# Folded values of two batches from one product of 128 keys, in layers 2 and 3 of a four-layer gated cross-attention network

**Profiler page.** The page is one execution under the profiler, slowest core; times in us unless marked ns, Lnnn a source line. Parts: engine busy times, 40 slices in busy tenths (PEclk is TensorE's granted clock), DMA queues, the critical chain, the costliest instruction groups (busy, mean ns, idle before and its releaser), DMA issues. The chain is left out here.

```text
span 1163.4 us, 23798 instructions
## 1 busy us (share of the span) xinstructions
PE 1048.0 (90%) x7366; PEld 757.9 (65%) x7366; DVE 903.0 (78%) x2320; ACT 599.1 (51%) x1266; POOL 638.2 (55%) x952
## 2 busy tenths in 40 slices
PE   7999887888998899999999998999999999999544
PEld 5666564555565679767777766779966676766313
DVE  3999966999998668677778887667667888878395
ACT  3555533555554335355555552235446776765564
POOL 2555553432255755288766778834227777776203
PEclk7999997999999899999999998999999999999865
DMA  8997020000000126400000000025300000000002
GB/s 222 389 401 279 1 84 0 2 2 2 2 25 29 35 79 172 124 21 22 22 19 20 26 20 28 28 69 133 105 8 20 21 22 19 19 8 1 0 0 73
DMA packets 71555, 74.16 MB, mean 64 GB/s; under 512 B 9866, under 2 KB 57492, under 8 KB 71316
## 3 DMA queue, kind: packets, MB, share of 16 engines
q1 hardware_dynamic: 65300, 60.13, 16.2%
q0 software_dynamic: 6144, 12.64, 3.7%
HBM read 26.97 MB, written 45.78 MB: 63 GB/s over the span
## 5 line engine op out<-in xcount | busy, mean ns | idle before, releaser
L1306 DVE TENSOR_REDUCE nmax<-S 128x16 f32<-128x1024 f32 (+1 forms) x128 | 139.3, 1088 | 72.5 <-PE S L2035 42.6
L785 POOL TENSOR_TENSOR arena<-arena,zinv 128x1024 f32<-128x1024 f32 (+1 forms) x96 | 154.8, 1613 | 64.0 <-DVE zinv L1398 63.3
L2035 PEld LDWEIGHTS OX<-arena,pT 128*128 128x128 f32 x1280 | 151.4, 193 | 45.8 <-issue 45.2
L2035 PE MATMUL OX<-arena,pT 128*128 128x128 f32 x1280 | 166.2, 281 | 5.3 <-ACT pT L1084 5.3
L1084 ACT ACTIVATE pT<-PT 128x512 f32<-128x512 f32 x224 | 123.7, 596 | 58.6 <-PE PT L2266 58.2
L1364 DVE TENSOR_TENSOR arena<-S,nmax 128x1024 f32<-128x1024 f32 (+1 forms) x128 | 136.0, 1062 | 0.0
L753 POOL TENSOR_TENSOR inverse<-moments,eps 128x2 f32<-128x2 f32 (+1 forms) x111 | 21.6, 195 | 206.4 <-DVE moments L1359 149.8
L2266 PE MATMUL PT<-ident,arena 128*128 128x128 f32 x896 | 125.9, 282 | 4.9 <-POOL arena L785 4.3
L1009 ACT ACTIVATE arena<-arena 128x1024 f32<-128x1024 f32 (+1 forms) x128 | 120.9, 944 | 15.4 <-DVE arena L1364 14.2
L2266 PEld LDWEIGHTS PT<-ident,arena 128*128 128x128 f32 x896 | 102.2, 144 | 36.6 <-POOL arena L785 26.4
L761 POOL TENSOR_TENSOR inverse<-inverse,neg_half 128x2 f32<-128x2 f32 (+1 forms) x148 | 98.7, 667 | 11.8 <-POOL inverse L753 0.2
(11 more groups left out here) (382 smaller groups left out, 2459.8 us busy)
## 6 DMA issues: line engine op xcount, KB each, us to landing
x_sorted<-q_in SPq DMA_DIRECT2D x37, 387.0 KB, 5.2
y_sorted<-q_in SPq DMA_DIRECT2D x37, 384.0 KB, 4.8
arena<-x_sorted SPq DMA_DIRECT2D x62, 129.0 KB, 2.4
y_sorted<-arena SPq DMA_DIRECT2D x62, 128.0 KB, 2.1
x<-in_x SPq DMA_DIRECT2D x4, 512.0 KB, 7.1
out<-x SPq DMA_DIRECT2D x8, 256.0 KB, 2.3
moe_flat<-y_sorted,pos POOLq DMA_INDIRECT x96, 2.6
moe_flat<-in_L_gate_up_T SPq DMA_DIRECT2D x1, 1280.0 KB, 6.8
```

The costliest lines, as they stand in the source:

```text
L785: pool.tensor_tensor(pr, pr, z, ALU.mult).then_inc(s.probs_done, 1)
L1306: dve.tensor_reduce(nmax[:, p, 0:H], S[p][:, 0:W].rearrange("p (h k) -> p h k", h=H), AX.X, ALU.max, negate=True).then_inc(s.max_done, 1)
L2035: return pe.matmul(out, lhsT, rhs, start=start, stop=stop)
```

**Old kernel.**

| what | value |
|---|---|
| time, median of 3 runs | 1164.66 us (1162.82 to 1169.07) |
| profiled execution: time, span | 1165.17 us, 1163.4 us |
| TensorE (PE) busy | 1048.0 us, 90% |
| VectorE (DVE) busy | 903.0 us, 78% |
| ScalarE (ACT) busy | 599.1 us, 51% |
| GpSimd (POOL) busy | 638.2 us, 55% |
| attention of layer 2, layer 3 | about 490 to 705 us, 860 to 1080 us of the span |

**Reference program.**

```python
def _L2_xattn_ref(x, context, Wq, Wk, Wv, Wo, bo):   # layer 3: the same with affine layernorm and a key mask
    HEADS, DIM_HEAD = 16, 64
    q = (x @ Wq)...; k = (context @ Wk)...; v = (context @ Wv)...      # split into 16 heads of 64
    attn = softmax(einsum('bhnd,bhmd->bhnm', q, k) * DIM_HEAD ** -0.5)
    out = einsum('bhnm,bhmd->bhnd', attn, v)
    return out.reshape(B, N, HEADS * DIM_HEAD) @ Wo + bo
...
x = x + tanh(g_xattn[2]) * _L2_xattn_ref(_layernorm(x), ctx_768, ...)
x = x + tanh(g_ffn[2]) * _L2_ffn_ref(_layernorm(x), ...)       # 8 experts, top 2, and 2 shared ones
x = x + tanh(g_xattn[3]) * _L3_xattn_ref(_layernorm(x), ctx_768, ..., mask)
x = x + tanh(g_ffn[3]) * _L3_ffn_ref(_layernorm(x), ...)       # fake-quantized
```

**Patch.** It acts in layers 2 and 3 only. A value fill now takes the 128 keys of two batches (a pair) and the heads of one parity e: one product of 128 keys by 512 columns in the place of two of 64 keys. GV then holds batch n on partitions 64n to 64n+63, and V wants head parity e on partitions 64e to 64e+63, so ScalarE copies GV out with two instructions of 64 partitions, one for each batch. A pair needs four fills (half 0 or 1, parity 0 or 1), made in the two even steps of the four steps before the pair is used. V becomes a ring of four batches (two pairs), which reaches over the place of the attention weights; so the load of layer 3's weights waits for the end of layer 2's attention.

```diff
+        self.paired = l > 1
...
+        V_pairs = arena[:, 8192:12288].rearrange("p (q b c) -> p q b c", q=2, b=2)
         wq_in = arena[:, 10240:11264]
...
+                if l == 3:
+                    sp.wait_ge(s.out_done, a.tile0)
...
 # ScalarE, filled(k)
+                        if a.paired:
+                            pair, half, e = i + 1, r // 2, k
+                            if not is_pair(pair):
+                                return
+                            done(act, s.v_done, a.fill0 + 4 * pair + 2 * half + e)
+                            if half == 0 and e == 0:
+                                done(act, s.out_done, a.tile0 + 4 * pair - 5)
+                            for n in range(2):
+                                ins = act.activation(V_pairs[64 * e:64 * e + 64, pair % 2, n, BANK * half:BANK * half + BANK],
+                                                     GV[64 * n:64 * n + 64, :], ACT.Copy)
+                            ins.then_inc(s.v_evac, 1)
+                            return
...
 # TensorE, fill(k)
-                                done(pe, s.v_evac, a.fill0 + a.halves * (2 * i + (r + 3) // 2) - 1)
+                                done(pe, s.v_evac, a.fill0 + a.halves * (2 * i + (r + 3) // 2 + a.paired) - 1)
...
+                        elif a.paired:
+                            pair, half, e = i + 1, r // 2, k
+                            if not is_pair(pair):
+                                return
+                            if e == 0:
+                                pe.wait_ge(s.add_row_made, 2 * a.l)
+                                done(pe, s.g_evac, a.gfill0 + a.halves * min(2 * i + r // 2 + 2, BATCHES - 1) + 1)
+                            else:
+                                done(pe, s.v_evac, a.fill0 + 4 * pair + 2 * half + e - 1)
+                            rows = N[0:DC + 1, 8 * half:8 * half + 8, :].rearrange("p (c e) d -> p e c d", e=2)[:, e, :, :]
+                            mm(GV[:, :].rearrange("p (c d) -> p c d", d=D), ctxT[0:DC + 1, group_at(a.l, pair) * P:group_at(a.l, pair) * P + P],
+                               rows).then_inc(s.v_done, 1)
...
                             for e in range(2):
-                                keys = ctx_b[0:DC + 1, par, :] if a.l == 0 else ctxT[0:DC + 1, batch_at(a.l, b) * KEYS:batch_at(a.l, b) * KEYS + KEYS]
-                                ins = mm(GV[64 * e:64 * e + 64, :].rearrange("p (c d) -> p c d", d=D), keys, rhs[:, e, :, :])
+                                ins = mm(GV[64 * e:64 * e + 64, :].rearrange("p (c d) -> p c d", d=D), ctx_b[0:DC + 1, par, :], rhs[:, e, :, :])
...
 # TensorE, output()
-                        pe.wait_ge(s.v_evac, a.fill0 + a.halves * vb + a.halves)
+                        pe.wait_ge(s.v_evac, a.fill0 + (4 * i + 4 if a.paired else a.halves * vb + a.halves))
+                        values = V_pairs[:, i % 2, r // 2, :] if a.paired else V[:, (r // 2) % 2, :]
...
-                            ins = mm(OX[:, 2 * P:3 * P], pT[:, r % 2, P * c:P * c + P], V[:, (r // 2) % 2, P * c:P * c + P],
+                            ins = mm(OX[:, 2 * P:3 * P], pT[:, r % 2, P * c:P * c + P], values[:, P * c:P * c + P],
```

More of the change, by code:

```diff
@@ L2239, in fill @@
                             if k == 0:
-                                if a.l == 0:
-                                    pe.wait_ge(s.ctx_b_done, b + 1)
+                                pe.wait_ge(s.ctx_b_done, b + 1)
                                 m = b + 1 if not isinstance(b, int) else min(b + 1, BATCHES - 1)
```

**Effect.** Run time went up by 0.76%.

| what | before | changed |
|---|---|---|
| time, median | 1164.66 us (1162.82 to 1169.07) | 1174.57 us (1172.98 to 1179.35) |
| ratio, 95% interval | | 1.0076 (1.005 to 1.0102) |
| profiled execution: time, span | 1165.17, 1163.4 us | 1172.98, 1171.2 us |
| PE, DVE, ACT, POOL busy | 1048.0, 903.0, 599.1, 638.2 us | 1041.8, 903.6, 640.2, 638.0 us |

Each kernel ran five times here. The kernel became slower, by 0.5 to 1.0%. TensorE works 6 us less and ScalarE 41 us more.

What follows compares the result with a forecast made beforehand. TensorE was taken to set the pace in layers 2 and 3. Of at most 20.5 us, the new wait left 0.15 us a step, 32 times, 4.8 us: 1160 us, range 1151 to 1167.

Steps and rivals of the forecast that it cites:

- the products: Value fills, layers 2 and 3: one 128-key product takes 0.86 us against 1.01 for two 64-key ones; even step 6.32.
- upper bound of 20.5 us: Most that cheaper value fills could save: 0.64 us a step, 16 value steps a layer, two layers.
- the size of the new wait: Between value fills, layers 2 and 3: TensorE waits 0.45 to 0.5 us for two copies, leaving 0.15 us a step.
- the late load: Layer 3's weight load, now sent later, still has some 50 us before its first use.
- opening and drain: Start and end of the changed layers 2 and 3: their effects should about cancel.
- The way to the other side that it named: ScalarE delays xT or exponentials by a further 0.4 us each value step: 1173 us; chance of over 0.5% slower 0.12.

**Why the prediction was wrong.**

It forecast 1160 us (1151 to 1167), faster; measured were 1174.57 us, a ratio of 1.0076 (1.005 to 1.0102).

**The main cause.** The change makes TensorE's products cheaper but gives each value fill two copies on ScalarE for one, and there is a single PSUM bank for all fills, so the next fill waits for both. With the bank copied out whole again by one instruction (which leaves out the parting by head parity, so that the values lie in another order), all else as changed, the kernel took 1158.13 us, 0.9922 of the kernel before, where the changed kernel is at 1.0076; with the two half copies put into the kernel before and its products left alone it took 1178.75 us, 1.0096. The length of a value step in layer 3, scores to scores, shows both halves of the change:

| value step, us | one copy of 128 partitions | two copies of 64 |
|---|---|---|
| two products of 64 keys | 6.96 (before) | 7.31 |
| one product of 128 keys | 6.39 | 7.00 (changed) |

The product gains 0.57 us while the copy is single; the second copy then costs 0.61, and what is left is a loss of 0.04 us a step. The Trainium skill, TensorEngine Tiling (Array Packing), section PSUM Bottleneck, warns for tiled products that once TensorE is made faster the copying out of PSUM may become the bottleneck. The changed trace agrees, with TensorE idle 0.41 us between the two value fills, waiting for ScalarE.

**Right: the products.** It held that a 64-key pair costs 1.01 us, since the two overlap, that one 128-key product would cost 0.86, and that a step free of waits would be 6.32 us. Measured were 0.87 and, with one copy, 6.39. Its upper bound of 20.5 us for both layers was somewhat high: it counted 32 steps of 0.64 us, and the traces have 28 value steps with fills and an output, 0.57 us each, 16 us in all, and 1.25 us more in the last value step of each layer, which has no fills any more (7.42 to 6.80 and 6.96 to 6.33).

**The step that failed first: the size of the new wait.** It said that the two copies would end so that the second fill starts some 2.2 us after the first, a wait of 0.45 to 0.5 us, which left 0.15 us a step, 4.8 us in all. The mechanism was right and the size was not. The second fill started 2.31 us after the first (964.00 to 966.31), 0.56 after TensorE would have been ready (the 0.41 us that the trace shows as idle count from the end of the last transpose, which overlaps what follows it), and it then took 0.97 us to the output's first product where 0.86 was assumed. Both misses are 0.11 us, and together they are more than the 0.15 us gain. The first comes from pricing two copies of 64 partitions by a row of two copies of 128, which take 1.08 us: two of 64 take 1.20. With two whole copies in their place the step was 6.88 us, 0.12 less.

The second lies in the weights of the fill. The first fill's weight load starts 0.10 us ahead of its product (963.90, 964.00), beside the work before it; that of the released fill starts with its product (both 966.31). With one copy the load started 0.03 us ahead (965.35, 965.38) and the second fill took 0.94 us. From weight load to the output's or transposes' first product it is 0.97 us in all three. So a fill that waits for a copy cost up to 0.10 us here on top of its wait, and even with one copy the second fill is released only just in time.

**The step that was missed: the late load.** It said that layer 3's weights would still arrive some 50 us before their use. They arrived by 730 us and were first used at 767.9, 38 us later: in time, and not the point. The load now goes out while GpSimd waits for the last scatters of its tokens. GpSimd then waits 2.75 us where it did not wait, the splits of x behind it come later, and TensorE waits 1.03 and 1.62 us for two of them. With this one wait added to the kernel before, the kernel took 1171.81 us, a ratio of 1.0024 (1.0001 to 1.0047); with the load held back past the scatters in the changed kernel, the ratio was 1.0049 for 1.0076 and the 2.75 us were gone. In the traces, from the last router product of layer 2 to the last product of layer 3's fold, this is 60.3 us with the late load alone for 57.3 before, and 56.6 with the load held back for 61.3 in the changed kernel. That is about 3 us; the changed kernel's stretch is 1 us longer still, and its mean granted clock up to the fold was 0.92 for 0.96.

**The step that was put at nothing: opening and drain.** It said that they would cancel. In the opening there are no transposes between the fills, so each copy stands bare: the wait between two value fills of layer 2's opening grew from 0.70 to 1.29 us, and the next one, behind ScalarE's table load for the exponential, from 0.80 to 1.72. The opening grew by 2.4 us in layer 2; with a single copy it grew by 0.2 (480.72 to 510.22 for 476.99 to 506.26), so the copies made it. In layer 3 the same waits grew from 0.70 to 1.28 and from 1.49 to 2.38 us, 1.5 us in sum. The ends of the layers gave back 0.6 us each, in the last value step, which has no fills any more. That is 3.9 us for 1.25, and they do not cancel.

**The way to the other side that it named** was ScalarE falling behind, with xT late, and 1173 us. That did not happen: ScalarE idled 0.58 us before xT after a value step in layer 3. It costs by its latency between two fills of one bank, not by its total work. That 1173 us lies near the measured time is chance.

**What stays open.** These terms give about 1 us for the steps, 3 for the load, 4 for the openings, 1 for the fills moved ahead of layer 3's attention (the expert layer there takes 99.1 to 99.8 us in the four kernels with moved fills and 98.5 to 98.6 in the three without), less 1 for the last steps: some 8 us, an estimate, of the 9 to 10 measured. The profiled executions also differ by 3 us ahead of all this, in code that the change leaves alone. The granted clock is a part of that at most: it is 0.94 there in the changed kernel and 0.95 before, but the kernel with one copy took as long as the changed one (480.7 us) at 0.95. Whether the medians hold a share of it was not settled.

**What to carry to other kernels.**

Price a merged product together with its copy out: halving the product instructions of a bank was worth nothing here, because the copy out doubled and the next fill wanted the same bank. The place to look is the time from the start of one fill to the start of the next, not ScalarE's total busy time. When a buffer grows over the place of another, ask what the load that now comes later will meet in the DMA queues, not only whether it is in time for its use. In an opening, with no other work between two fills, the second copy's 0.59 us stood in full.

**What the runs showed of the hardware.**

- A ScalarE copy of 512 columns takes about as long for 64 partitions as for 128: 591 and 598 ns in the mean. The Trainium skill, ScalarE: Activation LUTs, section What ACT_TABLE_LOAD costs, prices an instruction by its columns (186 ns + 0.833 ns a column without a pointer operand, an estimate of 613 ns here) and says that neighbours overlap by about 93 ns. The trace agrees for 128 partitions, where one takes 0.60 us and the second starts 0.49 us after the first. It differs for 64: they take 1.20 us for two, and the copy of 128 partitions behind them starts at 966.28, when they have ended (965.06 + 1.20). For those the measurement decides: in the changed kernel's trace nothing starts before a copy of 64 partitions has ended. Ahead of one an overlap does occur: at 884.53 us such a copy starts 0.11 us before the xT ahead of it has ended.
- Two products of 64 columns by 512 that fill the two halves of the array take 1.01 us as a pair and lengthen what stands around them: the eight transpose instructions behind them 1.03 us for 0.88, and the output 1.98 for 1.79. With products of 128 keys both are back at 0.88 and 1.79. That is 0.34 of the 0.57 us that the product gained. The weight loads fit this: in the kernel before those of the first value fill, of the transposes and of the output start with their products (968.32, 969.32, 971.36), while in the changed kernel that of the first fill starts 0.10 us ahead.
- After an idle time of 0.41 us, the two instructions of a 128-key product held TensorE 0.97 us (966.31 to 967.28), where without a wait they hold it 0.87 (964.00 to 964.87): the weight load starts with the product and no longer 0.10 us ahead of it.
- A load of 1.8 MB (at 335 to 402 GB/s in the changed kernel), sent while small scatters of another queue were under way, came with a wait of 2.58 to 3.24 us for the landing of a scatter in four traces; in the three traces without the load at that place there was none.
